# Graph layer with residual norms on one core: the mean of x is subtracted by ScalarE, row by row, instead of by VectorE

**Trace summary.** The page is one execution under the profiler, slowest core; times in us unless marked ns, Lnnn a source line. Parts: engine busy times, 40 slices in busy tenths (PEclk is TensorE's granted clock), DMA queues, the critical chain, the costliest instruction groups (busy, mean ns, idle before and its releaser), DMA issues.

```text
span 899.3 us, 13477 instructions
## 1 busy us (share of the span) xinstructions
PE 648.1 (72%) x3490; PEld 507.0 (56%) x3490; DVE 614.2 (68%) x2083; ACT 473.2 (53%) x1332; POOL 734.5 (82%) x551
## 2 busy tenths in 40 slices
PE   0667767767777768667784875787149999999996
PEld 0557657656676757556674765677024444444443
DVE  5565866666666667666563654567069999999994
ACT  0536544444444444444452533342028888888887
POOL 7777888888888888888888878785589999999992
PEclk9877876676666676776656555566559999999999
DMA  7996444444444444444444343422344454545422
GB/s 246 419 398 165 87 84 86 84 85 84 64 81 76 84 85 84 84 85 85 76 67 74 58 76 50 101 17 12 57 123 157 165 178 161 186 155 184 166 96 111
DMA packets 76097, 106.47 MB, mean 118 GB/s; under 512 B 36979, under 2 KB 55939, under 8 KB 74243
## 3 DMA queue, kind: packets, MB, share of 16 engines
q1 hardware_dynamic: 40416, 94.75, 31.5%
q0 software_dynamic: 34496, 9.96, 15.3%
q10 hardware_dynamic: 1122, 1.04, 0.4%
HBM read 61.92 MB, written 43.79 MB: 118 GB/s over the span
## 4 chain that ended last, share of the span: by engine, by line
POOL 40%; issue 19%; DMA 16%; DVE 9%; ACT 9%; PE 4%; SPq 2%; ACTq 1%; DVEq 0%; POOLq 0%
POOL sums L444 29%; DMA sums<-arena 11%; POOL arena L430 9%; DVE ss L798 8%; DMA sums<-xc 4%; ACT arena L567 4%; ACT arena L588 2%; ACT arena L593 2%; SPq L323 2%; PE ps L946 1%; PE ps L951 1%; PE ps L941 1%; DMA bet<-in_beta 1%; DMA arena<-sums 1%; POOL arena L462 0%
## 5 line engine op out<-in xcount | busy, mean ns | idle before, releaser
L444 POOL DMA_INDIRECT sums<-arena x196 | 311.3, 1588 | 70.8 <-issue 58.4
L430 POOL DMA_INDIRECT arena<-in_table,arena x196 | 197.2, 1006 | 59.6 <-issue 52.3
L892 PE MATMUL ps<-arena 128*128 128x196 bf16 x784 | 129.8, 355 | 97.8 <-ACT arena L502 97.3
L905 PEld LDWEIGHTS ps<-arena 128*128 128x128 f32 x980 | 172.6, 267 | 11.9 <-DVE arena L752 3.3
L892 PEld LDWEIGHTS ps<-arena 128*128 128x128 bf16 x784 | 108.4, 143 | 111.9 <-ACT arena L502 104.4
L905 PE MATMUL ps<-arena 128*128 128x49 f32 x980 | 166.0, 343 | 3.1 <-DVE arena L752 3.1
L502 ACT ACTIVATE arena<-arena 128x512 bf16<-128x512 int32 x196 | 129.7, 711 | 24.1 <-DMA arena<-in_attr 12.6
L567 ACT ACTIVATE arena<-ps,rs 128x48 f32<-128x48 f32 x552 | 116.2, 339 | 0.1
L509 ACT ACTIVATE arena<-ps,arena 128x512 bf16<-128x512 f32 x49 | 33.6, 686 | 154.9 <-PE ps L850 154.9
L698 DVE SCALAR_TENSOR_TENSOR arena<-arena 128x128 f32<-128x128 int32 x196 | 100.1, 548 | 0.0
L681 DVE SCALAR_TENSOR_TENSOR ps<-arena,ps 128x196 f32<-128x196 f32 x196 | 75.1, 424 | 35.0 <-PE ps L892 35.0
(11 more groups left out here) (107 smaller groups left out, 1094.2 us busy)
## 6 DMA issues: line engine op xcount, KB each, us to landing
sums<-xc SPq DMA_DIRECT2D x14, 1372.0 KB, 22.8
out<-arena SPq DMA_DIRECT2D x45, 408.0 KB, 2.6
xc<-in_x SPq DMA_DIRECT2D x44, 408.0 KB, 4.5
arena<-in_src_row SPq DMA_DIRECT2D x49, 256.0 KB, 3.2
arena<-sums SPq DMA_DIRECT2D x45, 220.5 KB, 2.9
arena<-sums SPq DMA_DIRECT2D x45, 196.0 KB, 2.8
arena<-in_attr SPq DMA_DIRECT2D x49, 80.0 KB, 3.9
arena<-in_table,arena POOLq DMA_INDIRECT x196, 4.2
```

The source lines that it names most:

```text
L430: pool.indirect_dma_start(tg[r][:, t, :], None, table, bass.IndirectOffsetOnAxis(ap=cols[:, g:g + 1], axis=0)).then_inc(s_tg[r], 16)
L444: pool.indirect_dma_start(sums, bass.IndirectOffsetOnAxis(ap=idx[r][:, t:t + 1], axis=0), agg[q][:, t, :], None, compute_op=ALU.add).then_ ...
L892: last = mm(p_look[g][:, b * ZW:(b + 1) * ZW], above[f % 2][:, k, t * P:(t + 1) * P], zdiff[:, k, :], start=(k == 0), stop=(k == ZK - 1))
L905: last = mm(p_agg[:, k * S:(k + 1) * S], mk[:, o:o + P], rhs[:, t, :], start=(t == k), stop=(t == C - 1))
```

**Old kernel.**

| what | value |
|---|---|
| time, median of 3 runs | 898.4 us |
| profiled execution | 901.18 us, its span 899.3 us |
| GpSimd (POOL) busy | 734.5 us, 82% |
| TensorE matmuls (PE) busy | 648.1 us, 72% |
| VectorE (DVE) busy | 614.2 us, 68% |
| ScalarE (ACT) busy | 473.2 us, 53% |
| within 200 to 400 us of the span: POOL / DVE / ACT busy | 162.75 / 132.60 / 94.63 us of 200 |
| last scatter issued, first read of `sums` | 643.87 us, 647.10 us |
| TensorE clock granted, mean | 0.749 of full speed |

**Computes.**

```python
gate = silu(edge_attr @ W1.T + b1) @ W2.T + b2
gate = gate + sum(emb[type[src]] * (emb[type[dst]] @ adaptW.T))
cw   = where(d < 6, 0.5 * (cos(pi * d / 6) + 1), 0)
msg  = gate * x[dst] * (cw * mult[dst])
agg  = segment_sum(msg, src) / clip(segment_sum(mult[dst], src), 1e-8)
y    = x + agg
r    = (y - mean(y)) / sqrt(var(y) + 1e-5) * gamma + beta
out  = layernorm(x + r)
```

**Patch.** VectorE still sums each row of the piece, and now writes the 17 negated means into the upper half of `xsum`, which has the name `xneg`. ScalarE adds them to the rows of `xc`, with 17 instructions of 48 elements per partition, each with its row's value as bias, one chunk later, at the end of its turn. VectorE overwrites `xneg` only when ScalarE is through with the piece before. The node stage is as it was.

```diff
+        xneg = xsum[:, CJ:2 * CJ, :]
...
+            def centre(c):
+
+                act.wait_ge(s_xn, c - (PEEL - 2))
+                lo = (c - (PEEL - 1)) * CJ
+                for j in range(lo, lo + CJ):
+                    last = nc.scalar.activation(xc[:, j, :], xc[:, j, :], ACT.Identity, bias=xneg[:, j - lo, :])
+                last.then_inc(s_xd, 1)
+
             def turn(c, f, more=True):
                 if more:
                     compare(c + 1, f + 1, (0, 1))
...
                     evacuate(c - 1, f - 1)
                 if more:
                     compare(c + 1, f + 1, (3,))
+                if c >= PEEL and more:
+                    centre(c - 1)
+                if not more:
+                    centre(c - 1)
...
                 if piece:
                     dve.wait_ge(s_xs, c - (PEEL - 2))
-                    V.scalar_tensor_tensor(xc[:, bass.ds(lo, CJ), :], xsum[:, 0:CJ, :].broadcast_to([P, CJ, H]), -1.0 / H,
-                                           xc[:, bass.ds(lo, CJ), :], ALU.mult, ALU.add).then_inc(s_xd, 1)
+                    if c >= PEEL:
+                        dve.wait_ge(s_xd, c - (PEEL - 1))
+                    V.tensor_scalar(xneg, xsum[:, 0:CJ, :], -1.0 / H, None, ALU.mult).then_inc(s_xn, 1)
                 dve.wait_ge(s_m2, c + 1)
...
             dve.wait_ge(s_x, 32)
             lo = XLOOP
+            dve.wait_ge(s_xd, NCH - PEEL)
             V.reduce_sum(xsum[:, :, :], xc[:, lo:XJ, :], axis=AX_X).then_inc(s_xs, 1)
```

More of the change, by code:

```diff
@@ L258, in gnn_resnorm @@
         s_xd = sem("s_xd")
+        s_xn = sem("s_xn")
         s_agg = [sem(f"s_agg{q}") for q in range(TRING)]
```

**Estimate beforehand.** The prediction took GpSimd's indirect DMAs, 11.7 us per chunk, to bound the edge stage. With the moved work off that path and the node stage unchanged, the sum was 0, perhaps a microsecond less: 898.2 us, range 895.3 to 902.5.

**Outcome.** The edit hardly moved the run time (-0.27%).

The changed kernel takes 895.87 us (median of 22 runs, 894.2 to 899.89) against 898.47 us (22 runs, 896.15 to 901.8): the ratio is 0.9973, with a 95% interval of 0.9963 to 0.9984, so about 2.6 us are gained. The profiled execution has a span of 894.9 us, before 899.3 us. Single executions of one kernel differ by some 5 us, and the profiled one of before was slower than its median (901.18 against 898.47 us; changed: 896.64 against 895.87 us), so two traces show mechanisms; sizes come from the medians.

What follows compares the result with a forecast made beforehand.

Steps and rivals of the forecast that it cites:

- GpSimd bounds the edge stage: Edge stage: GpSimd issues indirect DMAs back to back; four scatters and about 3.3 gathers make 11.7 us per chunk.
- the 0.8 us per chunk taken from VectorE: Edge stage, VectorE: the 1.00 us subtraction is replaced by a small product, off the path that sets the time.
- their lead: Edge stage: two evacuated chunks, some 23 us of scatters, lie between a late message and an idle GpSimd.
- ScalarE's 17 instructions: Edge stage, ScalarE: 0.21 to 0.30 us each, 3.6 to 5.1 us per chunk; fits beside 5.5 busy of 11.7 us.
- The new loop: Edge stage: VectorE's small product waits for ScalarE's subtraction of the piece before; 11.0 to 12.5 us, small excess eaten by lead.
- the strongest way to a slower kernel: Edge stage: unoverlapped ScalarE instructions of 0.38 us make the loop 13.8 us, giving about 940 us; slower by over 0.3%: 0.15.
- The 40 us added there: Edge stage: time added once the lead is used up, if the loop takes 13.8 us; gives about 940 us.
- The node stage was to stay: Node stage, after the edge stage: claimed not to change, so it adds 0 to the sum.
- The mis-sized term: GpSimd's DMAs: perhaps a microsecond less if GpSimd is disturbed less by VectorE.
- the likeliest case: Whole kernel: time within 0.3% of before, chance 0.71; faster by over 0.3% had 0.14, slower 0.15.

**Why the prediction was right, and what it under-sized.**

The kernel went from 898.47 to 895.87 us. The main cause of the gain of 2.6 us: VectorE's subtraction over a piece reads two tensors in SBUF, the on-chip memory, and an indirect DMA that GpSimd begins meanwhile takes longer, as if held until it is over: a gather that began 0.18 us into it took 1.64 us instead of 0.94 us. GpSimd sets the time of the edge stage, so what its DMAs lose is lost to the kernel. With the row sums in PSUM instead, so that the same 1.00 us instruction reads only one tensor in SBUF, and with nothing moved to ScalarE, the kernel took 896.35 us against 898.62 us (0.9969); with the instruction put back into the changed kernel beside ScalarE's part it took 901.2 us (1.0027), and all gathers and scatters together 6.5 us more on GpSimd than in the changed kernel. The size is only in part accounted for: with the change they took 1.2 us less in all (507.3 against 508.5 us, one execution each), about half of the 2.6 us; what makes up the rest stays open.

- That GpSimd bounds the edge stage, and that neither the 0.8 us per chunk taken from VectorE nor the work given to ScalarE lies on its path: right. The changed kernel's evacuations still waited for landings of scatters, 42.7 us in 27 waits (124.6 us in 32 before): the messages kept a part of their lead.
- ScalarE's 17 instructions were to take 3.6 to 5.1 us per chunk: 3.93 us. They start 0.23 us apart, 322 ns long each (median), so they overlap by about 0.1 us. The Trainium skill, page ScalarE: Activation LUTs, section "What ACT_TABLE_LOAD costs", states an overlap of about 93 ns for ACTIVATEs back to back, and 280 ns plus 0.833 ns per element with a bias operand, which is an estimate of 320 ns for 48 elements. The trace agrees, with 322 ns.
- The new loop, in which VectorE's small product waits for ScalarE's subtraction of the piece before, was put at 11.0 to 12.5 us, against 11.7 us of GpSimd's work: too long. It came to 10.2 us without the wait for a landing; from the small product to the end of the gates it took 5.5 us (320.91 to 326.38), where the forecast had 6.4 us. So it did not bind, and the strongest way to a slower kernel, through this loop, did not come. (The 40 us added there do not follow from the forecast's own figures: 13.8 - 11.7 us over 35 chunks, less a lead of 23 us, is 50 us.) With two buffers for the means, so that the 174.5 us of VectorE's waiting vanish, the kernel took 895.36 us (0.9958), an interval that overlaps that of the changed kernel.
- The node stage was to stay. From the last scatter to the end it took 255.5 us before and 253.2 us after, one execution each; but 253.1 us in the kernel with the instruction put back, which was slower than before, and 254.1 to 254.9 us in the three others that were faster. So its length does not go with the time; whether some of the 2.6 us is won there stays open.
- The mis-sized term: "perhaps a microsecond less if GpSimd is disturbed less by VectorE". The kernel gained 2.6 us (1.4 to 3.3 us by the interval). The term was named but not worked out, and its size could have been bounded: in the trace of before the indirect DMAs that began during the subtraction carried 7.2 us above their shortest. Of that the relief kept 2.3 to 3.3 us by the medians: 2.6 us with the change, 2.3 us with the row sums in PSUM, 3.3 us with two buffers for the means, 2.6 us with the subtraction left out. A reason for the smaller part can be seen in the traces: GpSimd meets VectorE's other instructions with two inputs in SBUF. A pair of mask instructions (0.61 and 0.75 us, back to back) goes with 8.3 us of longer DMAs in the changed kernel, and with 2.9 us before. The forecast's likeliest time, 898.2 us, was 2.3 us too high; the measured one lies 0.6 us above the lower end of the range (895.3 us), and the 0.27% gained just within the 0.3% that had most of the chance. That the time came out in the likeliest case is in part luck.

**What to carry to other kernels.**

Where GpSimd issues indirect DMAs back to back and sets the time, look through the timeline for VectorE instructions with two tensors in SBUF beside it, and compare GpSimd's durations inside and outside of them: a constant sum of offset and duration, 1.81 us here, is the mark of a wait. Such an instruction can go to ScalarE, or have one operand in PSUM at the same length (996 ns here), even when VectorE has time to spare. Expect only a part of the sum that you count (2.3 to 3.3 us of 7.2 us here), as GpSimd meets the next such instruction; and a busy neighbour or a long wait off the path, as the 174.5 us here, can be left.

**What the runs showed of the hardware that was not expected.**

- An indirect DMA on GpSimd was held by VectorE's subtraction, with its two inputs in SBUF, only where it began during it: begun 0.4 to 0.6 us before, a gather took 0.98 us; begun 0.03 us into it, 1.78 us. A gather held by it ended 1.81 or 1.82 us after the start of the 1.00 us instruction in both kernels that had it, with one exception (1.89 us). The subtraction itself took 0.99 to 1.00 us in all 44 cases before. In the 0.61 us mask instruction of the changed kernel the border lay a little behind its start: a gather begun 0.04 us into it took 1.02 us, those begun 0.10 to 0.14 us into it 1.37 to 1.39 us. What GpSimd reads at that moment the traces do not show; the offsets lie in SBUF, and that they are what is read was not tried.
- TensorE's granted clock, 0.749 of full speed before, was 0.71 in the changed kernel (895.87 us) and in the one with the old instruction kept (901.2 us), and 0.749, 0.758 and 0.765 in the three in which VectorE did not wait for ScalarE (two buffers for the means 895.36 us, sums in PSUM 896.35 us, no subtraction 896.04 us). The clock does not go with the time. Between 200 and 400 us of the span it was 0.58 with the change and 0.69 before, both means between the two levels (0.5 is 1.2 GHz, 1 is 2.4 GHz), and TensorE's busy time there was 161.85 us against 142.61 us; the kernel was faster all the same.
